# Edge attention of a graph layer: edge features laid out transposed by the host, node sums by segment rank, VectorE on half groups of 512 edges

## What was changed

The host now hands over the edge features already transposed, 8 KB in one piece per partition and group, so the kernel's transposes and ScalarE's copies of them go. It also hands over source, destination and previous edge's destination laid out by columns. The matrix `same` is made by comparing an edge's rank among the segments of its tile (made once, in `prepare`) with the column number, so the broadcast load of the group's destinations to all partitions goes; the sum of a segment lands in a row by rank, and maximum and node number travel through the same matmul (297 columns in place of 264). VectorE works on halves of 512 edges with one instruction in place of two. The gathers wait half by half for the product of the group two before. `count_edges` in `prepare` has three VectorE instructions in place of one.

```diff
 def prepare(...):
-            for a, view in enumerate((src_v, dst_v)):
-                eng.dma_start(rows_i[:, a, 0:full].bitcast(I32),
-                              view[0:full * P].rearrange("(k p) e -> p k e", p=P)).then_inc(rows_in, 16)
...
+            for to, of in ((dst_t[:], cols[1]), (prev_t.bitcast(I32), cols[2]), (src_t[:], cols[0])):
+                eng.dma_start(to, of).then_inc(cols_in, 16)
...
+            eng.tensor_tensor(new_f, dst_t[:], prev_t.bitcast(I32), ALU.not_equal).then_inc(turns_made, 1)
...
+            for n in range(2):
+                eng.tensor_scalar(rank_f[:, n * HALF:(n + 1) * HALF], psum[4 + n][:, 0:HALF], -1.0, float(P - 1),
+                                  ALU.mult, ALU.add)
...
             def count_edges(i, b, u):
-                eng.tensor_scalar(count_hits[b], nodes_of[b].bitcast(I32), node_f[:, bass.ds(i, 1)], 0.0, ALU.is_le,
-                                  ALU.add, accum_out=cnt[:, bass.ds(i, 1)]).then_inc(counted, 1)
+                nodes = nodes_of[b].bitcast(I32)
+                eng.tensor_tensor(turns[b][:, 1:P], nodes[:, 1:P], nodes[:, 0:P - 1], ALU.not_equal)\
+                   .then_inc(turn_found, 1)
+                eng.tensor_scalar(count_hits[b], nodes, node_f[:, bass.ds(i, 1)], 0.0, ALU.is_le,
+                                  ALU.add, accum_out=cnt[:, bass.ds(i, 1)])
+                eng.wait_ge(turn_found, i + 1)
+                eng.scalar_tensor_tensor(later_hits[b][:, 1:P], nodes[:, 1:P], node_f[:, bass.ds(i, 1)],
+                                         turns[b][:, 1:P], ALU.is_gt, ALU.mult,
+                                         accum_out=dist[:, bass.ds(i, 1)]).then_inc(counted, 1)
 def edges_and_mix(...):
         @block.sync
             def load(g, b):
                 if seen(g, 2):
-                    hold(eng, eaT_ps, PAIRS * (g - 1), passed)
-                eng.dma_start(ea[b], edge_rows[:, bass.ds(g * G, G), :]).then_inc(ea_in[b], 16)
+                    hold(eng, e_ps, HALVES * (g - 1), passed)
+                eng.dma_start(ea[b].rearrange("p (o k) n -> p o (k n)", o=1), edge_rows[bass.ds(g, 1), :, :]
+                              .rearrange("o p c -> p o c")).then_inc(ea_in[b], 16)
                 if seen(g, 2):
                     hold(eng, keep_ready, g - 1, passed)
-                    hold(eng, same_ready, g - 1, passed)
...
-                eng.dma_start(dst_all[b].rearrange("p t e -> p (t e)").bitcast(I32),
-                              dst[bass.ds(g * G * P, G * P)].rearrange("(o e) -> o e", o=1)
-                              .to_broadcast([P, G * P])).then_inc(all_in[b], 16)
         @block.gpsimd
             def step(g, b, u, mix):
-                if seen(g, 2):
-                    eng.wait_ge(alpha_ready, PAIRS * (g - 1))
                 hold(eng, index_ready, 2 * g + 2, passed)
                 for t in range(G):
-                    done = gathered[b][t // 2]
+                    if t % HT == 0 and seen(g, 2):
+                        hold(eng, prod_ready, HALVES * (g - 2) + t // HT + 1, passed)
+                    done = gathered[b][t // HT]
         @block.tensor
-            def transposes(g, b, u, j):
...
-            def project(g, j):
...
+            def project(g, b, u, h, part):
+                n = HALVES * g + h
+                if h == 0 and part == 0:
+                    eng.wait_ge(ea_in[b], 16 * (u + 1))
+                if part == 0 and seen(n, 2):
+                    eng.wait_ge(ve_ready, n - 1)
+                for t in range(part * HT // 2, (part + 1) * HT // 2):
+                    e = (h * HT + t) * P
                     for c in range(KD):
-                        mm = eng.matmul(E_ps[j % 2][:, t * D:(t + 1) * D], eaT[j % 2][:, t * KD + c], we[:, c],
+                        mm = eng.matmul(E_ps[h][:, t * D:(t + 1) * D], ea[b][:, c, e:e + P], we[:, c],
                                         start=c == 0, stop=c == KD - 1)
...
-                    eng.matmul(U[t % 2][:, 0:MSG], same[b][:, t], msg[b][:, t], start=True, stop=True)\
+                    eng.matmul(U[t % 2][:, 0:ROW], same[b][:, t], msg[b][:, t], start=True, stop=True)\
                        .then_inc(u_ps, 1)
...
+                for n in range(2):
+                    if exists(g):
+                        project(g, b, u, 1, n)
+                    if n == 0 and exists(g - 1):
+                        scores_to_rows(g - 1, 1 - b)
+                mix_slot(mix, 0)
+                sum_nodes(g - 2, b, 0)
+                mix_slot(mix, 1)
+                if exists(g - 1):
+                    rows_back(g - 1)
+                mix_slot(mix, 2)
+                sum_nodes(g - 2, b, 1)
+                mix_slot(mix, 3)
+                mix_slot(mix, 4)
+                if exists(g + 1):
+                    project(g + 1, 1 - b, u + b, 0, 0)
+                mix_slot(mix, 5)
+                if exists(g + 1):
+                    project(g + 1, 1 - b, u + b, 0, 1)
+                mix_slot(mix, 6)
+                mix_slot(mix, 7)
         @block.scalar
-            def move(g, j):
...
-                eng.activation(eaT[j % 2].rearrange("p k n -> p (k n)"), T[j % 2][:], ACT.Copy).then_inc(eaT_sb, 1)
         @block.vector
-            def keys_and_values(g, b, u, j):
...
+            def keys_and_values(g, b, u, h):
+                n = HALVES * g + h
+                e4 = E_ps[h].rearrange("p (t c) -> p t c", t=HT)
+                eng.wait_ge(gathered[b][h], 32 * HT * (u + 1))
+                eng.wait_ge(e_ps, n + 1)
+                eng.tensor_tensor(kj[h], kv[b][:, half(h), 0:D], e4, ALU.add).then_inc(kj_ready, 1)
+                if seen(g, 2):
+                    eng.wait_ge(msg_ready, n - 3)
+                eng.tensor_tensor(ve[b][:, half(h)], kv[b][:, half(h), D:], e4, ALU.add).then_inc(ve_ready, 1)
...
+            def product(g, b, h):
+                eng.wait_ge(kj_ready, HALVES * g + h + 1)
+                eng.tensor_tensor(kj[h], kj[h], q[b][:, half(h)], ALU.mult).then_inc(prod_ready, 1)
...
-                eng.tensor_tensor(same[b], dst_all[b].bitcast(I32),
-                                  dst_cf[b].rearrange("p (t o) -> p t o", o=1).to_broadcast([P, G, P]),
-                                  ALU.is_equal).then_inc(same_ready, 1)
+                eng.tensor_tensor(same[b], row_no.rearrange("p (o n) -> p o n", o=1).to_broadcast([P, G, P]),
+                                  per_tile(rank_f, g, P), ALU.is_equal).then_inc(same_ready, 1)
...
+                eng.tensor_tensor(msg[b][:, :, PEAK], S[:, P + SG:P + 2 * SG].rearrange("p (t h) -> p t h", t=G),
+                                  per_tile(first_f, g, H), ALU.mult).then_inc(peaks_sb, 1)
+                eng.tensor_copy(msg[b][:, :, NAME], name_f[:, bass.ds(g * G, G)])
...
             def step(g, b, u, mix):
-                for j in range(PAIRS):
...
+                f, c = g - 1, 1 - b
+                if exists(g):
+                    keys_and_values(g, b, u, 0)
+                mix_slot(mix, 0)
+                if exists(f):
+                    scan_on(f)
+                if exists(g):
+                    product(g, b, 0)
...
+                if exists(g):
+                    keys_and_values(g, b, u, 1)
+                if exists(g) and exists(g + 2):
+                    name_rows(g + 2, b)
+                mix_slot(mix, 4)
+                if exists(f):
+                    weights_in(f, c)
+                if exists(g):
+                    product(g, b, 1)
+                if exists(f):
+                    messages(f, c, 0)
...
```

More of the change, by code:

```diff
@@ L40 @@
 ROW = MSG + H + 1
-CHUNKS = -(-TILES // P)
+HALVES = 2
+HT = G // HALVES
 FF = 1024
@@ L141, in build @@
         extra_d = dram("extra_d", [NP, ROW])
-        psum = [ctx.enter_context(nc.psum_tensor(f"bank{i}", [P, 512], F32)) for i in range(8)]
+        banks = ctx.enter_context(nc.psum_tensor("banks", [P, 8 * 512], F32))
+        psum = [banks[:, i * 512:(i + 1) * 512] for i in range(8)]
+        wide = [banks[:, i * 1024:(i + 1) * 1024] for i in range(2)]
         ident = sb("ident", [P, P])
@@ L151, in build @@
         node_f = sb("node_f", [P, NT])
-        ARENA = 49500
+        ARENA = 47800
         arena = sb("arena", [P, ARENA])
-        stage(prepare, ident, eps, src_t, dst_t, dst_f, state, node_f, last_i, Carve(arena, ARENA), x, src, dst,
+        stage(prepare, ident, eps, src_t, dst_t, (rank_f, first_f, name_f), state, node_f, last_i,
+                Carve(arena, ARENA), x, dst, (src_cols, dst_cols, prev_cols),
                 (L0_gnn_Wk, L0_gnn_Wv, L0_gnn_Wq, L0_gnn_Ws, L0_mix_Wk, L0_mix_Wv),
@@ L158, in build @@
                 kv_d, q_d, xn_d, xs_d, extra_d)
[L159 to L160 removed]
+        stage(edges_and_mix, ident, eps, src_t, dst_t, (rank_f, first_f, name_f), state, Carve(arena, ARENA), wide,
+                      dst, edge_cols, L0_gnn_We,
                       (L0_mix_Wq, L0_mix_Wo, L0_mix_W1, L0_mix_W2), (L0_mix_bq, L0_mix_b1),
@@ L196, in prepare @@
```

(158 more changed lines are left out.)

170 lines of the change are left out of this document (51 added, 119 removed).

## The program it belongs to

```python
q = (x @ Wq + bq).reshape(n, H, C)
k = (x @ Wk + bk).reshape(n, H, C)
v = (x @ Wv + bv).reshape(n, H, C)
e = (edge_attr @ We).reshape(-1, H, C)          # 106250 x 256 @ 256 x 256
kj = k[src] + e
alpha = jnp.einsum('ehc,ehc->eh', q[dst], kj) / jnp.sqrt(jnp.float32(C))
amax = jax.ops.segment_max(alpha, dst, num_segments=n)
ea = jnp.exp(alpha - amax[dst])
denom = jax.ops.segment_sum(ea, dst, num_segments=n)
alpha = ea / (denom[dst] + 1e-16)
msg = (v[src] + e) * alpha[:, :, None]
out = jax.ops.segment_sum(msg, dst, num_segments=n)
```

## The kernel as it stood

| what | value |
|---|---|
| time, median of 3 runs | 3741.23 us (3739.5 to 3744.05) |
| time of the profiled execution | 3774.93 us |
| its span | 3773.2 us |
| stretch 1000 to 2000 us (inside the edge stage): busy PE, DVE, ACT, POOL | 830.0, 782.4, 472.9, 762.6 us |
| the same stretch: gathers of key/value rows begun | 346, that is 43.25 groups of 8 |
| the same stretch: mean busy share of the 16 DMA engines, moved | 0.90, 267 GB/s |
| stretch 150 to 566 us (prepare): busy PE, DVE, POOL | 310.8, 283.5, 175.4 us |
| stretch 2830 to 3200 us (after the edge stage): busy PE, DVE, POOL | 80.6, 215.1, 113.6 us |

### One profiled run, no edit

The page is one execution under the profiler, slowest core; times in us unless marked ns, Lnnn a source line. Parts: engine busy times, 40 slices in busy tenths (PEclk is TensorE's granted clock), DMA queues, the critical chain, the costliest instruction groups (busy, mean ns, idle before and its releaser), DMA issues. The chain is left out here.

```text
span 3773.2 us, 58227 instructions
## 1 busy us (share of the span) xinstructions
PE 2766.3 (73%) x14366; PEld 2264.3 (60%) x14367; DVE 2563.8 (68%) x6382; ACT 1483.0 (39%) x3324; POOL 2236.8 (59%) x2068
## 2 busy tenths in 40 slices
PE   6888588888888888888788888788861033099992
PEld 3333367677667667777677776677650023089992
DVE  5777487777778777778787777778774674134444
ACT  3444144444444444444444444444430011034441
POOL 1222577777777777777777777777751522723331
PEclk9999799989999999999999999999985555599996
DMA  6333689999989988999898898989881421422226
GB/s 181 114 115 111 217 262 275 282 271 271 271 260 277 270 261 266 273 265 269 264 272 264 268 271 262 266 260 274 264 247 28 150 65 69 165 73 72 70 72 220
DMA packets 501090, 793.06 MB, mean 210 GB/s; under 512 B 56895, under 2 KB 383851, under 8 KB 500924
## 3 DMA queue, kind: packets, MB, share of 16 engines
q1 hardware_dynamic: 359244, 408.02, 38.3%
q0 software_dynamic: 120928, 365.60, 29.8%
q10 hardware_dynamic: 20880, 19.01, 1.5%
HBM read 582.39 MB, written 211.02 MB: 210 GB/s over the span
## 5 line engine op out<-in xcount | busy, mean ns | idle before, releaser
L689 POOL DMA_INDIRECT arena<-kv_d,arena x832 | 936.9, 1126 | 309.4 <-issue 255.0
L691 POOL DMA_INDIRECT arena<-q_d,arena x832 | 891.6, 1072 | 259.0 <-issue 259.0
L778 PE MATMUL bank<-arena 128*128 128x256 f32 x3328 | 870.4, 409 | 3.1 <-DVE arena L1026 3.0
L778 PEld LDWEIGHTS bank<-arena 128*128 128x128 f32 x3328 | 655.9, 208 | 88.2 <-ACT arena L898 3.7
L913 ACT ACTIVATE arena<-bank 128x264 f32<-128x264 f32 x832 | 299.9, 391 | 643.4 <-PE bank L802 633.8
L767 PE MATMUL bank<-ident,arena 128*128 128x128 f32 x1664 | 277.0, 293 | 370.0 <-DMA arena<-in_edge_attr 369.8
L767 PEld LDWEIGHTS bank<-ident,arena 128*128 128x128 f32 x1664 | 212.0, 150 | 408.1 <-issue 321.3
L802 PE MATMUL bank<-arena 128*128 128x264 f32 x1664 | 447.5, 392 | 4.4 <-DVE arena L1086 3.9
L898 ACT ACTIVATE arena<-bank 128x512 f32<-128x512 f32 x416 | 249.0, 599 | 421.3 <-PE bank L767 414.9
L802 PEld LDWEIGHTS bank<-arena 128*128 128x128 f32 x1664 | 301.5, 191 | 64.7 <-issue 18.2
L1025 DVE TENSOR_TENSOR arena<-arena,bank 128x512 f32<-128x512 f32 x416 | 281.1, 676 | 86.7 <-PE bank L778 73.0
(11 more groups left out here) (254 smaller groups left out, 4591.0 us busy)
## 6 DMA issues: line engine op xcount, KB each, us to landing
part_d<-arena SPq DMA_DIRECT2D x104, 1092.0 KB, 8.6
arena<-in_edge_attr SPq DMA_DIRECT2D x104, 1024.0 KB
arena<-in_dst SPq DMA_DIRECT2D x104, 512.0 KB, 4.9
slot_d<-arena SPq DMA_DIRECT2D x105, 136.0 KB
arena<-slot_d SPq DMA_DIRECT2D x105, 136.0 KB, 2.1
arena<-kv_d,arena POOLq DMA_INDIRECT x832, 6.2
arena<-q_d,arena POOLq DMA_INDIRECT x832, 5.9
kv_d<-arena SPq DMA_DIRECT2D x49, 256.0 KB, 2.0
```

What stands on the lines that cost most here:

```text
L689: eng.indirect_dma_start(kv[b][:, t], None, kv_d, bass.IndirectOffsetOnAxis(src_c[b][:, t:t + 1].bitcast(I32), 0)).then_inc(done, 16)
L691: eng.indirect_dma_start(q[b][:, t], None, q_d, bass.IndirectOffsetOnAxis(dst_c[b][:, t:t + 1].bitcast(I32), 0)).then_inc(done, 16)
L778: mm = eng.matmul(E_ps[j % 2][:, t * D:(t + 1) * D], eaT[j % 2][:, t * KD + c], we[:, c], start=c == 0, stop=c == KD - 1)
```

## On the chip

Run time went up by 0.63%.

| | before | after |
|---|---|---|
| time, median | 3742.64 us (3739.5 to 3745.52, 4 runs) | 3765.93 us (3763.36 to 3769.34, 4 runs) |
| ratio | | 1.0063, 95% interval 1.0046 to 1.008 |
| profiled execution: time, span | 3774.93, 3773.2 us | 3769.34, 3767.6 us |
| first gather of the edge stage begins at | 410.87 us | 427.34 us |
| last gather begins at | 2804.88 us | 2799.26 us |

The change made the kernel slower by 0.6%. The profiled execution of before took 32 us more than its timed runs, so the two spans can't simply be subtracted; one of the experiments takes a second trace of before. By the first gathers, the edge stage runs from about 411 us on, not from roughly 560 us: (2804.88 - 410.87) / 104 = 23.02 us per group.

What follows compares the result with a forecast made beforehand. GpSimd's gathers were taken to bound the edge stage at 23.1 us per group; 1.25 us of excess and 0.6 us of waiting saved over 104 groups gave about 190 us, less 10 us in prepare: 3560 us, range 3440 to 3680.

Steps and rivals of the forecast that it cites:

- the excess of the gathers over undisturbed ones: Edge stage: GpSimd gather time beyond 0.95 us each, put at 107 us per 1000, or 2.5 us per group.
- GpSimd sets the edge stage's pace: Edge stage: its 23.1 us per group are GpSimd's; savings on other engines pay only as far as GpSimd gets shorter.
- Drawn-out gathers come from busy DMA engines, and less traffic gives half of it back: Edge stage: excess is back-pressure of DMA engines 0.90 busy; removing 512 KB per group wins 1.25 us per group.
- the 190 us: Edge stage: total gain claimed, 1.85 us per group over 104 groups, bringing a group to 21.3 us.
- GpSimd's wait for VectorE, 0.6 us per group, goes: Edge stage: gathers wait only for products after the change, so 0.6 us of waiting per group goes.
- The longer prepare stage costs 10 us: Prepare stage: extra VectorE work may give 10 us back.
- The prediction's fallback: Edge stage: if the excess has another source and stays, only about 60 us are won, giving 3680 us.
- The undisturbed gather was held to be fixed at 0.95 us: Edge stage: 16 gathers at 0.95 us plus 0.30 us gaps would take 20.0 us per group.
- The rival, a chain of latencies of 24 us per group: Edge stage: half groups make engines wait in longer steps, 24 us per group, near 3835 us; chance of slower 0.08.

## Afterwards

### Why the prediction was wrong

The prediction was 3560 us, range 3440 to 3680 us, with 0.89 for faster; measured were 3765.93 us against 3742.64 us, 0.6% slower. The main cause: the edge stage goes at the beat of GpSimd's gathers, and these are drawn out by VectorE instructions with both inputs in SBUF, not by the DMA traffic that the change took away. So the excess of the gathers over undisturbed ones stayed at 2.5 us of a group's 22.6 us, and the prepare stage ahead became 16 us longer.

- **GpSimd sets the edge stage's pace: right.** After the change, gathers and the fixed 0.30 us gaps between them fill 1000 us of 1000, with 0.3 us of waiting. What was taken off TensorE, ScalarE and VectorE could win nothing there, as predicted.
- **Drawn-out gathers come from busy DMA engines, and less traffic gives half of it back: this step failed, and it carried 130 of the 190 us.** The prediction let 1.25 of the 2.5 us of excess per group go; none went. Between 1000 and 2000 us each of the changed kernel's 150 gathers over 1.08 us ends 0.77 to 0.84 us after a VectorE instruction with both inputs in SBUF; beside equally long ones with an input in PSUM none of 142 takes over 0.97 us. With the 512 KB load per group put back into the changed kernel, the mean busy share of the DMA engines rose from 0.82 to 0.88 and the time did not rise (3715.36 us, against 3760 and 3766 us without it on two other chips). With the product of queries and keys read out of PSUM, same bytes and same VectorE durations, the kernel took 3621.13 us, 145 us less, and 0.974 of the kernel before on the same chip; the product itself delays no gather then, and other instructions delay them less, since the beat moved.
- **What the change did to that excess: it gave none of it back.** Half groups made VectorE's instructions fewer and longer, 1.2 us in place of 0.67 us. By the rows between 1000 and 2000 us, 150 gathers of 707 took over 1.08 us, on average 1.66 us, against 188 of 692 and 1.51 us before. The excess was 2.5 us per group on both sides; over the whole edge stage it was 2.3 and 2.4 us in two traces before and 2.6 us after. With the long instructions of the changed kernel cut in two it fell to 1.7 us and the kernel took 3682.98 us, against 3760.11 us uncut on the same chip. That speaks for a cost of long instructions, though VectorE itself is not the limit; but cutting them moved the beat too, and the two are not separated.
- **GpSimd's wait for VectorE, 0.6 us per group, goes: right, but over-sized.** It went from 25.0 to 0.3 us per 1000 us. A second trace of the kernel before, at 3712.33 us, shows only 5.9 us of it: 0.13 us per group, 14 us in all. The page that was read came from an execution of 3774.93 us, 32 us over its median, and the size was taken from it.
- **The longer prepare stage costs 10 us: right in kind, under-sized.** The first gather began at 427.34 us in place of 410.87 us, 16.5 us later. With the two added VectorE instructions left out it began at 408.92 us and the kernel took 3751.62 us, on another chip. They stand ahead of the instruction that empties TensorE's PSUM buffer, on the path of each of 49 node tiles. The prediction's fallback, 3680 us if the excess stays, left this term out, and rested on the over-sized wait: the excess stayed, and the 60 us were not won.
- **The undisturbed gather was held to be fixed at 0.95 us: not quite.** It takes 0.96 us after the change; 0.01 x 16 x 104 is about 17 us. Why it does is open.
- **The rival, a chain of latencies of 24 us per group, did not happen:** groups pass every 22.6 us after the change (1000 x 16 / 707).

Of the 23 us lost, the prepare stage accounts for some 16. The other 7 are not traced one by one: the kernel before differs by more than that from chip to chip (medians 3706 to 3743 us), and on another chip the loss was 54 us, 1.4%. Where such a loss lies is seen against the second trace of before (3712.33 us, a different chip): the changed kernel's traced execution took 57 us more, 20 of them ahead of the first gather, 34 between the first and the last, and 3 behind. In the 34 the gathers took 50 us longer, 17 by the undisturbed gather's 0.01 us and 33 by more excess, and GpSimd's gaps and waits were 17 us shorter.

The Trainium skill, "SBUF — State Buffer", section "Who interferes with whom", says that such a VectorE instruction contends with a GpSimd instruction that reads SBUF. Its section "SBUF: two separate sides" says that the one that starts first keeps the shared ports for its whole instruction. The delays to the end of the instruction agree with both. A gather that starts first is another matter: with the load of destinations put back, VectorE's comparison took 1.25 us when a gather began 0.01 us ahead of it, and 1.23 us when the gather came later, so the gather did not keep VectorE out for its 0.95 us. The section "Who interferes with whom" also infers that such an instruction takes only the read side of the shared ports and that descriptor generation needs the write side, and explains with it why DMAs were not stalled. Whether a gather, which takes its row numbers from SBUF, falls under that inference the page does not say; the 145 us that one product out of PSUM gave back show that these gathers are stalled, and the measurement decides.

### What to carry to other kernels

Where GpSimd's gathers set the pace, look in the timeline at which VectorE instruction runs beside each drawn-out one before blaming DMA traffic. Give VectorE's instructions one input from PSUM where the data passes through it anyway. Be wary of merging those with two SBUF inputs: it saved VectorE time that nobody needed, and each gather hit waited longer on average. An instruction added to a small loop costs time when it stands ahead of the one that frees a buffer for the busiest engine: here two of 0.29 and 0.35 us cost some 0.35 us in each round.

### What was not expected of the hardware

A gather that is held up does not always go on when the instruction it met ends: in the kernel before, one waited through three of VectorE's instructions in a row (0.68, 0.41 and 0.68 us) and took 2.43 us. And a hundredth of a microsecond decides: a gather that began 0.01 us ahead of a 1.25 us comparison took 0.95 us, one that began 0.08 us behind its start 1.97 us.

A periodic schedule makes the excess depend on how the gathers' beat falls on VectorE's: with the load of destinations put back, so with more DMA traffic, the changed kernel took some 45 to 51 us less, since the comparison then drew out 22 gathers in 45 runs and not 44 in 44. And one program, the kernel before, took medians of 3706 to 3743 us on three chips and 3775 us in one traced execution, with nearly the same excess (2.4 and 2.5 us per group) but 5.9 or 25.0 us of waits per 1000 us.
